# A graph network's edge softmax moved into the walk of its scores, chunk by chunk

## The chip, the cores and the metric

The kernel is one program on one NeuronCore of a Trainium2 chip. The metric is the device time of one execution in microseconds. Before the change it is 26462.38 us, the median of 3 runs (26454.38 to 26467.06).

## The reference

Four graph layers over 12,500 nodes of 64 features and 412,500 edges sorted by target (200,000 in both directions and a loop for each node), each followed by a layer norm of the node table plus the layer's result. The third is the attention layer that the change is about:

```
h_edge = ((atom[src] + bond) @ W).reshape(-1, H, D)          # 2 heads
h_node = (atom @ W).reshape(-1, H, D)
s = einsum('ehd,hd->eh', h_edge, attn_l) + einsum('nhd,hd->nh', h_node, attn_r)[dst]
s = where(s > 0, s, 0.2 * s)
ex = exp(s - segment_max(s, dst)[dst])
alpha = ex / segment_sum(ex, dst)[dst]
h = segment_sum(h_edge * alpha[..., None], dst).mean(axis=1)
h = relu(batch norm of h)
```

Layer one sums `x[src] * edge_weight` by target, layer two is a two-hop graph convolution (16 features in between), layer four a softmax by source over edge weights, whose sums are scattered into 8 tables in HBM.

## The kernel before

Edges are worked in 3328 steps of 128 (one edge per partition). A step's targets lie in one block of 128 nodes; `walk` computes each step's block and its tile of edges. Sums by target are matmuls: VectorE makes a one-hot matrix 128x128 of each edge's lane in its block (`lane_col`), TensorE multiplies it with the edges' rows into PSUM (`sums`), VectorE adds the result to the block's columns of `acc`. W is applied to nodes after the sum, and a score is a dot product of 64-wide rows with `v_rows`, W times the attention vectors.

Every walk is a loop of 104 passes of 32 steps (`BODY`), on each engine, in groups of 4 steps (`GROUP`); engines meet only through semaphores, in the order in which the code of each is written. One core has these walks, in this order:

1. weighted (`sum_by_lane("weighted")`): GpSimd gathers rows of x by an indirect DMA per step (line 630) into a ring of 16 (`rows`), from indices that ScalarE fills for 16 steps at a time (606); ScalarE scales them with the edge weight into `side` (680), VectorE makes the one-hots (706) and adds (759), TensorE multiplies (801).
2. two hop walks, `plain_hist` and `plain_dups`, the same without the scaling, with further VectorE work of their own.
3. `score_walk`: GpSimd gathers rows of `nodes2` (64 features and an inverse norm). SP loads the lanes of 8 steps to all partitions (858, 512 KB) and each step's 128x64 bond rows into `side` (950). VectorE compares the lanes with the partition number (882), TensorE picks the target's part of the score by 4 matmuls with `er` (923), 2 columns each, into `pa`; VectorE adds bond and gathered rows (890), multiplies the inverse norm into the edge weight (892), multiplies with two vectors (896), reduces (901) and adds `pa` (905) into `scratch`. The 905 raises `scored`, on which GpSimd's ring and the next index fill wait. ScalarE's queue spills the summed rows to HBM (962).
4. `edge_softmax`: scores turned to edge order through PE and HBM, the maximum of each target by scans over 3328 elements per partition in both directions (1060, 1061) with the carries between partitions by matmuls (1084, 1104), exp (1123), and back through HBM.
5. heads (`sum_by_lane("heads")`): SP reloads the spilled rows (845), ScalarE scales them for head 0 (691) and GpSimd for head 1 (661), VectorE makes one-hots of one step (751) and adds 130 columns (759), TensorE multiplies (801).
6. batch norm, `before_scatter`, `scatter_walk` (GpSimd scatters with an addition, 1179), `finish`.

Between walks stand blocks of whole-table work; all engines meet at the end of a block. `before_scores` stores `nodes2` (1402) and computes `er` by two products and two reductions of 6272 columns (1393, 1396).

## Time and profile before

| | us |
|---|---|
| median of 3 runs | 26462.38 |
| profiled execution, span from first to last instruction | 26449.6 |
| median less that span | 12.8 |
| weighted walk, from 204.5 | 4300.5 |
| score walk, from 13400.0 | 4268.4 |
| softmax, from 17668.4 | 198.4 |
| heads walk, to 19762.7 | 1895.9 |
| scatter walk, from 19969 | 6269.0 |

No time of the profiled execution as a whole is shown beside its span, so the median of the runs stands for it: the launch and what else lies around the span are in the 12.8 us.
### The profile page before, as it was taken

The numbers are of one execution on the slowest core, as the hardware profiler recorded it, in microseconds if no ns is written. First come the engines' busy times: TensorE is split into PE (matmuls) and PEld (weight loads), VectorE is DVE, ScalarE is ACT, GpSimd is POOL, SyncE is SP. The second block draws the span as 40 slices with busy tenths as digits, with TensorE's granted clock in tenths as the row PEclk, the third lists the DMA queues.
The fourth block names the chain that finished last, engine by engine and source line by source line (L and its number), as shares of the span: only waits on it lengthen the run. The fifth ranks groups of instructions, "written<-read, shape, count | busy, mean of one in ns | idle before, by whom it ended". The sixth has DMA issues, their size and how long they took to land. (4 is left out here: it accounts for less than half of the span.)

```text
span 26449.6 us, 316173 instructions
## 1 busy us (share of the span) xinstructions
PE 12397.0 (47%) x54698; PEld 11580.9 (44%) x54699; DVE 11106.5 (42%) x36910; ACT 3045.2 (12%) x11920; POOL 19467.1 (74%) x20123
## 2 busy tenths in 40 slices
PE   3333333677777533333333333326664444444443
PEld 2333333666666533333333333325554444444442
DVE  2222223555555555555544444458872111111112
ACT  1222221000000000000000000004441111111111
POOL 6777776777777777777757777755546888888885
PEclk6555555555555555555555555557775555555555
DMA  2111111100000122222245545542214555555555
GB/s 36 25 25 25 25 25 22 42 6 6 6 6 6 25 58 58 59 58 58 59 101 129 129 128 129 129 118 59 58 50 78 88 87 86 87 87 87 87 87 96
DMA packets 1862170, 1677.75 MB, mean 63 GB/s; under 512 B 1275672, under 2 KB 1423896, under 8 KB 1861496
## 3 DMA queue, kind: packets, MB, share of 16 engines
q1 hardware_dynamic: 893882, 1172.43, 15.6%
q0 software_dynamic: 908352, 394.20, 15.3%
q10 hardware_dynamic: 59904, 110.78, 1.1%
q14 instruction: 23, 0.19, 0.0%
q8 instruction: 9, 0.15, 0.0%
HBM read 1409.78 MB, written 266.19 MB: 63 GB/s over the span
## 5 line engine op out<-in xcount | busy, mean ns | idle before, releaser
L630 POOL DMA_INDIRECT rows<-hop,idx x6656 | 6549.1, 984 | 2091.3 <-issue 2089.2
L1179 POOL DMA_INDIRECT scattered<-rows,idx x3328 | 5255.9, 1579 | 1163.9 <-issue 885.7
L759 DVE TENSOR_TENSOR acc<-acc,sums 128x16 f32 (+2 forms) x13312 | 2837.0, 213 | 5886.1 <-PE sums L801 4556.0
L801 PE MATMUL sums<-rows,onehot 128*128 128x16 f32 x13312 | 3136.3, 376 | 3915.6 <-DMA rows<-hop,idx 3781.3
L801 PEld LDWEIGHTS sums<-rows,onehot 128*128 128x128 f32 x13312 | 2965.5, 328 | 4201.6 <-DVE acc L759 2595.9
L630 POOL DMA_INDIRECT rows<-in_x,idx x3328 | 3279.3, 985 | 1064.9 <-issue 988.1
L630 POOL DMA_INDIRECT rows<-nodes,idx x3328 | 3245.4, 975 | 1102.5 <-issue 869.9
L1218 PE MATMUL pa<-side,onehot 128*128 128x65 f32 x6656 | 1631.0, 424 | 3190.2 <-ACT side L1264 3189.2
L1218 PEld LDWEIGHTS pa<-side,onehot 128*128 128x128 f32 x6656 | 1487.6, 329 | 3324.1 <-ACT side L1264 1789.0
L801 PE MATMUL sums<-side,onehot 128*128 128x65 f32 x6656 | 1614.6, 421 | 2703.3 <-ACT side L680 2568.3
L923 PE MATMUL pa<-er,onehot 128*128 x6656 | 1549.7, 355 | 2793.2 <-DVE onehot L882 2793.2
L1202 DVE TENSOR_TENSOR onehot<-bcast,src_col 128x512 f32<-128x512 f32 x832 | 576.6, 693 | 5183.4 <-PE pa L1218 5183.4
L923 PEld LDWEIGHTS pa<-er,onehot 128*128 128x128 f32 x6656 | 1482.4, 328 | 2860.6 <-issue 2860.6
L801 PEld LDWEIGHTS sums<-side,onehot 128*128 128x128 f32 x6656 | 1482.2, 328 | 2835.7 <-issue 1890.0
L706 DVE TENSOR_TENSOR onehot<-lanes_free,lane_col 128x512 f32<-128x512 f32 x2498 | 1743.9, 698 | 1021.6 <-issue 594.0
L606 ACT ACTIVATE idx<-src_col 128x16 uint32 (+1 forms) x834 | 179.5, 215 | 13467.3 <-PE sums L801 9024.0
L807 PE MATMUL hist<-bcast,onehot 128*128 128x98 f32 x6656 | 1671.3, 433 | 8.2 <-DVE bcast L742 6.3
L1233 PE MATMUL sums<-xcur,onehot 128*128 x6656 | 1574.0, 418 | 92.7 <-DVE onehot L1197 92.7
L801 PE MATMUL sums<-bcast,onehot 128*128 128x130 f32 x6656 | 1287.5, 360 | 624.0 <-DVE acc L759 603.5
L1233 PEld LDWEIGHTS sums<-xcur,onehot 128*128 128x128 f32 x6656 | 1502.6, 333 | 102.8 <-issue 93.0
L807 PEld LDWEIGHTS hist<-bcast,onehot 128*128 128x128 f32 x6656 | 1514.9, 333 | 14.1 <-DVE bcast L742 12.5
L801 PEld LDWEIGHTS sums<-bcast,onehot 128*128 128x128 f32 x6656 | 1131.3, 257 | 780.1 <-DVE acc L759 751.4
(233 smaller groups left out, 11637.1 us busy)
## 6 DMA issues: line engine op xcount, KB each, us to landing
bcast<-src_rows SPq DMA_DIRECT2D x832, 512.0 KB, 4.6
bcast<-lane SPq DMA_DIRECT2D x832, 512.0 KB, 4.0
summed_edges<-side ACTq DMA_DIRECT2D x416, 260.0 KB, 2.1
rows<-hop,idx POOLq DMA_INDIRECT x6656, 2.4
side<-in_edge_attr SPq DMA_DIRECT2D x3328, 32.0 KB
rows<-summed_edges SPq DMA_DIRECT2D x208, 260.0 KB, 2.7
side<-summed_edges SPq DMA_DIRECT2D x208, 260.0 KB, 2.7
rows<-in_x,idx POOLq DMA_INDIRECT x3328, 2.5
```

The costliest lines, as they stand in the source:

```text
L606: act.activation(idx[:, half * RING:(half + 1) * RING], table[:, at], ACT.Copy).then_inc(s.idx_filled, 1)
L630: pool.indirect_dma_start(out=rows[:, k % RING, 0:width], out_offset=None, in_=table, in_offset=bass.IndirectOffsetOnAxis(ap=idx[:, k:k + ...
L706: nc.vector.tensor_tensor(onehot[:, slot * GROUP:(slot + 1) * GROUP, :], lanes_free[:, :].unsqueeze(1).to_broadcast([P, GROUP, P]), lane_c ...
L759: nc.vector.tensor_tensor(to, to, sums[:, j % SUMS, 0:width], ALU.add).then_inc(s.adds, 1)
L801: nc.tensor.matmul(sums[:, j % SUMS, 0:width], onehot[:, j % (2 * GROUP), :], of, start=True, stop=True).then_inc(s.matmuls, 1)
L807: last = nc.tensor.matmul(hist[:, 0:NB], hist_lo[:, j, :], hist_hi[:, j, :], start=False, stop=False)
L923: last = nc.tensor.matmul(pa[:, at:at + 2], onehot2[:, slot * GROUP + j, :], er[:, bass.ds(blocks_of[(k + j) % RING], 1), :].rearrange("p ...
L1179: pool.indirect_dma_start(out=d.scattered[t], out_offset=bass.IndirectOffsetOnAxis(ap=idx[:, k:k + 1], axis=0), in_=rows[:, k % RING, :], ...
L1202: nc.vector.tensor_tensor(onehot[:, slot * GROUP:(slot + 1) * GROUP, :], bcast[:, half, slot * GROUP * P:(slot + 1) * GROUP * P] .rearrang ...
L1218: last = nc.tensor.matmul(pa[:, slot * 512 + j * FX:slot * 512 + (j + 1) * FX], onehot[:, slot * GROUP + j, :], side[:, slot * GROUP + j, ...
L1233: nc.tensor.matmul(sums[:, slot * GROUP + j, 0:FX], onehot2[:, slot * GROUP + j, :], xcur[:, bass.ds(blocks_of[(k + j) % RING], 1), :].rea ...
```

## The change

`score_walk`, `edge_softmax` and the heads walk become one `attention_walk`. It goes through chunks of 64 steps, 16 slots of 4 steps each. A slot scores group g of chunk c; slots 0 to 6 carry the softmax of chunk c-1; and the heads' sums run 8 slots behind the softmax (`LAG`), so each slot from the 25th on also has a group of heads. The running maximum of the target that straddles two chunks is kept, and its sums are rescaled at the start of a chunk (`straddle`). The first two chunks and the tail stand outside the loop; the loop has 25 passes of 32 slots. `all_slots` gives every engine but GpSimd and SP this order. ScalarE scales the rows for both heads, 8 per slot. Rows of an edge stay in SBUF (`edge_rows`, two chunks in `scratch`), so nothing is spilled.

The dot products of the gathered nodes are made per node: `before_scores` computes four products and reductions, two of them ahead of the store of `nodes2`, whose rows grow from 65 to 67. The dot products of the bonds move to the weighted walk, which loads each step's bond rows on SP into `bond_ring`, multiplies and reduces them on VectorE and stores 128x2x16 scores per 16 steps on ScalarE's queue; the attention walk loads the scores per chunk and, a second time, the bond rows. `lane_col` starts one element into its tile. The clearing of the scatter tables moves from `edge_softmax` to `before_scatter`, and that of `acc` into the first 14 slots.

```diff
+XW = F + 3
+CS = 64
+NG = CS // GROUP
+LAG = 8
...
+    d.nodes2 = dram("nodes2", [NB * P, XW])
+    d.bond_scores = dram("bond_scores", [S // RING, P, 2, RING])
...
+                            if kind == "weighted" and q == RING // GROUP - 1:
+                                half = k // RING
+                                act.wait_ge(s.bond_dotted, i * (BODY // 2) + (8 + RING // 2 * (half + 1)))
+                                act.dma_start(d.bond_scores[bass.ds(i * 2 + half, 1)]
+                                              .rearrange("o p h s -> (o p) h s"),
+                                              bond_out[:, half, :, :]).then_inc(s.bond_stored[half], 16)
...
+                            if kind == "weighted":
+                                q, half, place = k % RING // GROUP, k // RING, k % RING
+                                if place == 0:
+                                    dve.wait_ge(s.bond_stored[half], i * 16 + 16)
+                                dve.wait_ge(s.bond_in[q], i * (2 * 16 * GROUP) + 16 * GROUP * (half + 1))
+                                nc.vector.tensor_tensor(
+                                    dots[:, :, :, :],
+                                    bond_ring[:, place:place + GROUP, :].unsqueeze(2).to_broadcast([P, GROUP, 2, F]),
+                                    v_rows[:, 0:2, :].unsqueeze(1).to_broadcast([P, GROUP, 2, F]),
+                                    ALU.mult).then_inc(s.bond_dotted, 1)
+                                dve.wait_ge(s.bond_dotted, i * (BODY // 2) + (8 + k // 2 + 1))
+                                nc.vector.tensor_reduce(
+                                    bond_out[:, half, :, place:place + GROUP],
+                                    dots[:, :, :, :].rearrange("p s h f -> p h s f"), AX.X,
+                                    ALU.add).then_inc(s.bond_dotted, 1)
...
+                            for c in range(BODY // CHUNK):
+                                if c % 2 == 0:
+                                    tiles_of = tile_numbers(i * BODY + c * CHUNK)
+                                sp.wait_ge(s.bond_dotted, places_free)
+                                sp.reg_add(places_free, places_free, 4)
+                                for j in range(c % 2 * CHUNK, c % 2 * CHUNK + CHUNK):
+                                    sp.dma_start(bond_ring[:, j, :], edge_attr[bass.ds(tiles_of[j] * P, P), :],
+                                                 ).then_inc(s.bond_in[j // GROUP], 16)
...
+        def all_slots(engine, slot):
+            for number in range(2):
+                for g in range(NG):
+                    slot(Chunk(None, number), g, True, number == 1, number == 1 and g >= LAG)
+            with engine.Fori(0, (CHUNKS_ALL - 2) // 2) as i:
+                for number in range(2, 4):
+                    for g in range(NG):
+                        slot(Chunk(i, number), g, True, True, True)
+            for g in range(NG):
+                slot(Chunk(None, CHUNKS_ALL), g, False, True, True)
+            for g in range(LAG):
+                slot(Chunk(None, CHUNKS_ALL + 1), g, False, False, True)
...
+                    def within_rows(chunk):
+                        dve.wait_ge(s.soft_pe, chunk(4, 9))
+                        nc.vector.tensor_scalar(fwd, pb[:, 0:P], 0.2, None, ALU.mult).then_inc(s.soft_dve, 1)
+                        dve.wait_ge(s.soft_dve, chunk(soft_steps, soft_steps + 5))
+                        nc.vector.tensor_tensor(score, pb[:, 0:P], fwd, ALU.max).then_inc(s.soft_dve, 1)
+                        dve.wait_ge(s.soft_dve, chunk(soft_steps, soft_steps + 6))
+                        row_scans(-BIG, -BIG)
...
+                    def slot(chunk, g, scoring, softening, heading):
+                        hc, hg = headed(chunk, g)
...
+                            dve.wait_ge(s.er_ready, chunk(NG, g + 1))
                             nc.vector.tensor_scalar(
-                                onehot2[:, slot * GROUP:(slot + 1) * GROUP, :].rearrange("p s e -> p (s e)"),
-                                bcast2[:, half, slot * GROUP * P:(slot + 1) * GROUP * P], lane_id[:, 0:1], None,
+                                onehot2[:, place * GROUP:(place + 1) * GROUP, :].rearrange("p s e -> p (s e)"),
+                                bcast2[:, half, place * GROUP * P:(place + 1) * GROUP * P], lane_id[:, 0:1], None,
                                 ALU.is_equal).then_inc(s.lane_onehots, 1)
...
+                        if heading:
+                            if hg % (RING // GROUP) == 0:
+                                blocks[0] = block_numbers(mybir.EngineType.DVE, hc(CS, hg * GROUP))
+                            dve.wait_ge(s.head_matmuls, matmuls_due)
+                            dve.reg_add(matmuls_due, matmuls_due, GROUP)
+                            head_onehots(hc(CS, (hg + 1) * GROUP), (hg + 1) % 2)
+                        if scoring:
+                            places = slice(g % 4 * GROUP, g % 4 * GROUP + GROUP)
+                            u = edge_rows[:, chunk.number % 2 * CS + g * GROUP:chunk.number % 2 * CS + (g + 1) * GROUP,
+                                          0:F]
...
                             nc.vector.tensor_tensor(u, u, rows[:, places, 0:F], ALU.add).then_inc(s.edge_sums, 1)
-                            at = bass.ds(i * BODY + k, GROUP)
+                            at = span(chunk(CS, g * GROUP), GROUP)
                             nc.vector.tensor_tensor(w_col[:, at], w_col[:, at],
                                                     rows[:, places, F:FX].rearrange("p s o -> p (s o)"),
                                                     ALU.mult).then_inc(s.edge_sums, 1)
-                            dve.wait_ge(s.edge_sums, ops + 1)
+                            if g == 0:
+                                dve.wait_ge(s.bond_scores_in[chunk.number % 2], chunk.in_pairs(16, 16))
+                            nc.vector.tensor_tensor(to, to, rows[:, places, FX:XW].rearrange("p s h -> p h s"),
...
+                                ALU.add).then_inc(s.scored, GROUP)
+                        if heading:
...
+                            dve.wait_ge(s.head_matmuls, matmuls_due)
+                            for j in range(GROUP):
+                                dve.wait_ge(s.head_adds, adds_due)
+                                dve.reg_add(adds_due, adds_due, 1)
...
+                                to = acc[:, bass.ds(blocks[0][(hg * GROUP + j) % RING], 1), :].rearrange(
+                                    "p o f -> p (o f)")
+                                nc.vector.tensor_tensor(to, to, sums[:, (hg * GROUP + j) % SUMS, 0:2 * FX],
+                                                        ALU.add).then_inc(s.head_adds, 1)
+                        if softening and g == 0:
+                            boundaries(chunk.before(1))
+                            within_rows(chunk.before(1))
+                        if softening and g == 2:
+                            across_rows(chunk.before(1))
+                        if softening and g == 3:
+                            less_maxima(chunk.before(1))
+                    all_slots(dve, slot)
...
+                    def ends_to_row(chunk):
+                        pe.wait_ge(s.soft_dve, chunk(soft_steps, soft_steps + 8))
+                        for c, ends in enumerate((fwd[:, P - 1:P], bwd[:, 0:1], edge_val[:, 4, :], edge_val[:, 5, :])):
+                            last = nc.tensor.matmul(hist[0:1, c * P:(c + 1) * P], ends, ident[:, :],
+                                                    start=True, stop=True)
+                        last.then_inc(s.soft_pe, 1)
...
+                    def slot(chunk, g, scoring, softening, heading):
+                        if softening and g == 0:
+                            turned(chunk.before(1))
+                        if softening and g == 1:
+                            ends_to_row(chunk.before(1))
+                        if softening and g == 3:
+                            carries_to_lanes(chunk.before(1))
+                        if softening and g == 5:
+                            turned_back(chunk.before(1))
+                        if scoring:
+                            if g % (RING // GROUP) == 0:
...
+                        if heading:
+                            hc, hg = headed(chunk, g)
+                            pe.wait_ge(s.scaled, scaled_due)
+                            pe.reg_add(scaled_due, scaled_due, 8)
+                            pe.wait_ge(s.head_onehots, hc(NG, hg + 1))
+                            pe.wait_ge(s.head_adds, adds_due)
+                            pe.reg_add(adds_due, adds_due, GROUP)
+                            for j in range(hg * GROUP, (hg + 1) * GROUP):
+                                nc.tensor.matmul(sums[:, j % SUMS, 0:2 * FX], onehot[:, j % (2 * GROUP), :],
+                                                 pairs[:, j % (2 * GROUP), :],
+                                                 start=True, stop=True).then_inc(s.head_matmuls, 1)
...
+                            act.wait_ge(s.head_matmuls, matmuls_due)
+                            act.reg_add(matmuls_due, matmuls_due, GROUP)
+                            for j in range(GROUP):
+                                step = hg * GROUP + j
+                                for h in range(2):
+                                    nc.scalar.activation(
+                                        pairs[:, step % (2 * GROUP), h * FX:(h + 1) * FX],
+                                        edge_rows[:, hc.number % 2 * CS + step, :], ACT.Copy,
+                                        scale=w_cols[:, hc.number % 2, h, step:step + 1]).then_inc(s.scaled, 1)
...
+                    for c, to in ((0, xcur[:, :, F + 1]), (1, xcur[:, :, F + 2]), (2, er[:, :, 0]), (3, er[:, :, 1])):
                         run(nc.vector.tensor_tensor(spare, feats,
-                                                    v_rows[:, 2 + h, :].unsqueeze(1).to_broadcast([P, NB, F]),
+                                                    v_rows[:, c, :].unsqueeze(1).to_broadcast([P, NB, F]),
                                                     ALU.mult))
-                        run(nc.vector.tensor_reduce(er[:, :, h], spare, AX.X, ALU.add))
+                        run(nc.vector.tensor_reduce(to, spare, AX.X, ALU.add))
+                        if c == 1:
+                            n.vec = run.count
+                    run(nc.vector.memset(edge_rows[:, :, F:FX], 1.0))
+                    run(nc.vector.memset(row_ends, -BIG))
+                    run(nc.vector.memset(from_right, -BIG))
```

On VectorE one group of the score walk was this (in such rows `bcast2` reads `bcast` and `onehot2` `onehot`; ISA and REGISTER_ALU are register and wait instructions):

```order
L882 TENSOR_SCALAR onehot<-bcast,lane_id 128x512 [waits er_ready]
L890 TENSOR_TENSOR side<-side,rows 128x4x64 [waits bond_loaded3,gathered3]
L892 ISA
L892 TENSOR_TENSOR w_col<-w_col,rows 128x4
L895 REGISTER_ALU
L896 TENSOR_TENSOR dots<-side,v_rows 128x512 [waits edge_sums]
L900 REGISTER_ALU
L901 TENSOR_REDUCE dot_sums<-dots 128x8 [waits edge_sums]
L904 REGISTER_ALU [waits edge_sums]
L905 ISA [waits er_ready]
L905 TENSOR_TENSOR scratch<-dot_sums,pa 128x8
```

It is now a slot like this, up to the first of four additions (`scratch<-scratch,rows` is the sum of bond and gathered rows in `edge_rows`, `bcast<-bcast` the scores in `raw`, 1057 the compare, 1033 the heads' one-hots):

```order
L1057 TENSOR_SCALAR onehot<-bcast,lane_id 128x512 [waits er_ready]
L1072 ISA [waits head_matmuls]
L1033 TENSOR_TENSOR onehot<-lanes_free,lane_col_tile 128x512
L1085 TENSOR_TENSOR scratch<-scratch,rows 128x4x64 [waits bond_loaded2,gathered2]
L1087 ISA
L1087 TENSOR_TENSOR w_col<-w_col,rows 128x4
L1092 TENSOR_TENSOR bcast<-bcast,rows 128x2x4
L1094 REGISTER_ALU
L1095 REGISTER_ALU [waits edge_sums]
L1096 TENSOR_TENSOR bcast<-bcast,pa 128x2x4 [waits er_ready]
L1112 ISA [waits head_adds,head_matmuls]
L1115 TENSOR_TENSOR acc<-acc,sums 128x130
```

The product and the reduction (896, 901) are gone, the heads' one-hots stand ahead of the scores, and the additions of 130 columns follow them, the first behind a wait for `head_matmuls`; the next slot's compare stands behind the fourth.

On TensorE one group of the score walk was this:

```order
L920 REGISTER_ALU [waits lane_onehots]
L923 ISA [waits scored]
L923 MATMUL pa<-er,onehot 128x2
L923 ISA
L923 MATMUL pa<-er,onehot 128x2
L923 ISA
L923 MATMUL pa<-er,onehot 128x2
L923 ISA
L923 MATMUL pa<-er,onehot 128x2
```

It is now this, the four matmuls of the heads being the last row:

```order
L1182 ISA [waits scored,lane_onehots]
L1185 MATMUL pa<-er,onehot 128x2
L1185 ISA
L1185 MATMUL pa<-er,onehot 128x2
L1185 ISA
L1185 MATMUL pa<-er,onehot 128x2
L1185 ISA
L1185 MATMUL pa<-er,onehot 128x2
L1193 REGISTER_ALU [waits scaled]
L1197 REGISTER_ALU [waits head_adds,head_onehots]
L1199 MATMUL sums<-bcast,onehot 128x130 x4
```

The heads' matmuls, which had a walk of their own, stand behind the score matmuls of the same slot, and those wait for the compare of that slot (`lane_onehots`). The body of the loop has 700 rows on VectorE and some 420 on TensorE, where the largest body before has about 220 on VectorE.

## Rows read from the trace of the kernel before

**Rows 1.** Page, part 1: busy time of each engine

```profile
PE 12397.0 (47%) x54698; PEld 11580.9 (44%) x54699; DVE 11106.5 (42%) x36910; ACT 3045.2 (12%) x11920; POOL 19467.1 (74%) x20123
```

**Rows 2.** Busy time by stage; columns stand in the first row

```profile
core 0: us, PE busy (x) PEld busy (x) DVE busy (x) ACT busy (x) POOL busy (x), PEclk, DMA share, GB/s
204.50:4505.00 4300.50, 1613.09 (x6650) 1480.88 (x6651) 1266.94 (x4156) 929.75 (x3535) 3279.33 (x3328) 0.50 0.15 25
4637.00:9018.00 4381.00, 3115.74 (x13314) 2909.06 (x13314) 2438.00 (x8320) 44.75 (x208) 3360.01 (x3328) 0.50 0.10 12
9045.00:13248.00 4203.00, 1566.82 (x6651) 1481.47 (x6650) 2289.67 (x10815) 44.75 (x208) 3183.07 (x3322) 0.50 0.24 58
13400.00:17668.40 4268.40, 1549.73 (x6656) 1482.44 (x6656) 2044.90 (x4992) 44.58 (x207) 3245.36 (x3328) 0.50 0.51 129
17668.40:17866.80 198.40, 25.79 (x124) 17.45 (x124) 124.07 (x59) 7.45 (x4) 5.02 (x9) 0.55 0.28 96
17866.80:19762.70 1895.90, 1287.50 (x6656) 1131.34 (x6656) 1536.16 (x6656) 886.36 (x3328) 1030.27 (x3328) 0.78 0.22 58
19969.00:26238.00 6269.00, 3039.21 (x13282) 2895.22 (x13281) 920.58 (x1657) 1034.39 (x4359) 5255.76 (x3328) 0.50 0.55 87
```

**Rows 3.** Groups by line: the gathers of the score walk

```profile
L630 POOL DMA_INDIRECT rows<-nodes,idx x3328 | 3245.4, 975 | 1102.5 <-issue 869.9 <-DVE scratch L905 144.2 <-DVEq L870 88.4
```

**Rows 4.** Timeline in the score walk: start, us, engine, line, operation

```profile
15006.10 0.51 DVE L882 TENSOR_SCALAR onehot<-bcast,lane_id 128x512 f32<-128x512 f32 x1
...
15006.84 1.86 PE L923 MATMUL pa<-er,onehot 128*128 x8 [2.82 <-DVE onehot L882]
...
15010.79 0.16 DVE L905 TENSOR_TENSOR scratch<-dot_sums,pa 128x8 f32 x1 [0.24 <-DVE dot_sums L901]
```

**Rows 5.** Groups by line and shape: VectorE's additions

```profile
L759 DVE TENSOR_TENSOR acc<-acc,sums 128x130 f32 x3328 | 954.6, 287 | 0.0
...
L759 DVE TENSOR_TENSOR acc<-acc,sums 128x65 f32 x3328 | 742.8, 223 | 2751.1 <-PE sums L801 2394.2 <-DVE acc L759 0.4
```

**Rows 6.** Timeline in the weighted walk

```profile
2001.12 0.69 DVE L706 TENSOR_TENSOR onehot<-lanes_free,lane_col 128x512 f32<-128x512 f32 x1
2001.41 1.22 POOL L630 DMA_INDIRECT rows<-in_x,idx  x1 [0.30 <-issue]
...
2002.79 1.94 PE L801 MATMUL sums<-side,onehot 128*128 128x65 f32 x8 [3.05 <-ACT side L680]
...
2004.87 1.32 DVE L759 TENSOR_TENSOR acc<-acc,sums 128x65 f32 x4 [3.06 <-PE sums L801]
...
2007.34 0.69 DVE L706 TENSOR_TENSOR onehot<-lanes_free,lane_col 128x512 f32<-128x512 f32 x1 [1.14 <-issue]
```

**Rows 7.** Timeline in the heads walk, clock low, then high

```profile
17868.33 3.83 PE L801 MATMUL sums<-bcast,onehot 128*128 128x130 f32 x16 [19.12 <-POOL bcast L661]
...
18505.03 1.16 PE L801 MATMUL sums<-bcast,onehot 128*128 128x130 f32 x8 [0.26 <-DVE acc L759]
```

**Rows 8.** Timeline of the softmax stage

```profile
17731.56 7.09 DVE L1060 TENSOR_TENSOR_SCAN acc<-acc,scratch 128x3328 f32<-128x3328 f32 x1
...
17766.37 0.41 DVE L1093 TENSOR_TENSOR_SCAN bcast<-bcast 1x128 f32<-1x128 f32 x1
...
17768.18 2.50 PE L1104 MATMUL pb<-ones,bcast 1*128 1x1 f32 x8 [3.55 <-DVE bcast L1095]
...
17852.39 10.68 DVE L1147 MEMSET acc<- 128x12740 f32 x1 [2.72 <-issue]
```

**Rows 9.** Timeline ahead of the score walk

```profile
13358.85 0.38 SPq L1402 DMA_DIRECT2D nodes<-xcur  x1
...
13379.02 6.69 DVE L1396 TENSOR_REDUCE er<-acc 128x98 f32<-128x6272 f32 x1
13400.00 0.96 POOL L630 DMA_INDIRECT rows<-nodes,idx  x1 [88.42 <-DVEq L870]
```

**Rows 10.** Page, part 3: queue that fetches instructions

```profile
q14 instruction: 23, 0.19, 0.0%
```

609 lines of the change are left out of this document (291 added, 318 removed).

## The prediction

> **What bounds the kernel now.** The totals first [rows 1]: GpSimd is busy for 74% of the span, more than any other engine, and no other engine reaches half. The table by stage says where that holds [rows 2]. In the weighted walk, the two hop walks, the score walk and the scatter walk GpSimd is busy for 76 to 84% of the stage. The rest is the pause of 0.30 us that follows each of its gathers, put down to its own issue; in the score walk 870 of its 1102 us idle are issue, and a gather has a mean of 975 ns [rows 3]. So a step costs 4268.4/3328 = 1.283 us there and a group of four steps 5.13 us, whatever VectorE (48% busy) and TensorE (36%) do. Two stages are not paced by gathers: the softmax between the walks, 198 us, and the heads walk, 1896 us or 0.570 us a step. In the latter VectorE is busy for 81% of the time. These three stages take 13400.0 to 19762.7, 6363 us, and they are what the change rebuilds.
>
> **What goes.** The softmax stage and the heads walk as stages of their own: 2094 us [rows 2]. The spill and the reload of 65-wide rows go too; they lay beside other work and are priced at nothing. If the new walk kept the gathers' pace of 5.13 us a group, almost all of the 2094 us would be saved. I forecast that it does not, because of the order of the work within a slot (a slot is one group of four steps of scoring plus one group of the heads).
>
> **The new slot.** The order excerpts show it. VectorE first compares the lanes (128x512), TensorE then does the four score matmuls and behind them, in the same queue, the four head matmuls, VectorE closes the slot with the four additions of 130 columns, which wait for the head matmuls, and only then turns to the next slot's compare. So one slot is a ring through both engines, and there is no second slot in flight. Its time, all at TensorE's lower clock: the compare 0.51 us, and from its end (15006.61) to the first matmul (15006.84) 0.23 [rows 4]. Eight matmuls, 16 records: 3.83, the row of eight with 130 columns; the four narrow ones alone take 1.86 in the score walk, so half of it, narrow as they are [rows 4, 7]. From the end of the matmuls (2004.73) to the first addition 0.14, and four chained additions of 65 columns 1.32 [rows 6]; 130 columns take 287 ns against 223 [rows 5], so 1.32 + 4 x 0.064 = 1.58. Sum: 0.51 + 0.23 + 3.83 + 0.14 + 1.58 = 6.29 us. What else VectorE does in a slot (heads' one-hots 0.69, the sum with the gathered rows, three small operations, each fourth slot a load of block numbers, seen as an idle of 1.14 before a one-hot [rows 6]) fits in the 3.8 us in which it would wait for TensorE. ScalarE's eight scalings run a slot ahead, and the queues of SP and GpSimd get more time than now, since GpSimd's ring of 16 rows now waits for VectorE. Bounds: 5.9 us if the first addition and the next compare start earlier than these rows show; 6.7 if every addition pays the idle of 0.24 that the row with two waits shows [rows 4] in place of its 0.14.
>
> **The softmax inside.** Each of 52 chunks issues 25 VectorE operations in slots 0, 2 and 3, after the additions, where nothing covers them. Six are scans over 128 or 130 elements at 0.41 [rows 8], eight are 128 wide at about 0.29 (taken from the 130-wide additions [rows 5]), eleven are narrow or copies at 0.16 [rows 4]: 2.5 + 2.3 + 1.8 = 6.6 us. TensorE has the row-end matmuls ahead of slot 1's scores, four of the eight in the 3.83 us row, 1.9, of which 0.5 lies under the compare: 1.4. The three matmuls of the carries are ahead of slot 3's: six records, 1.9 at the chained rate of eight in 2.50 [rows 8], 1.3 unchained at 1.86/8 each [rows 4], less the same 0.5: 0.8. Together 8.8 us a chunk. It may be 4.5 (operations overlapping, TensorE's part hidden) or 13 (each with a wait of 0.24 before it).
>
> **The other edits.** Loops: the loop body on VectorE has some 700 rows in place of at most 220, and on TensorE 420. The fetch queue moved 23 packets in the whole run before [rows 10], so today's loops are not read again. A body that isn't kept costs a wait at each of 25 jumps back. The nearest row is the idle of 2.72 before the first operation of new code [rows 8]: 0 to 68 us, I take 2 x 25 = 50, as the body is three times the largest of now. Weighted walk: a product (0.69, as the one-hots [rows 6]) and a reduction for each of 832 groups. VectorE is busy there for 1267 of 4300 us [rows 2] and idle for 3.06 before its additions [rows 6], so they are hidden from the walk. But a gather that starts at 2001.41 under a one-hot takes 1.22 in place of 0.94 [rows 6], and the product is another operation with two SBUF inputs. Now 0.28 of such a stretch is at most one per group; the product follows the one-hot directly, and the next gather starts 1.25 later, so most products fall between two gathers. Bounds 0 and 150 us, taken at 50. The bond loads (3328 of 32 KB on SP) use a DMA share that is 0.15 in this stage and 0.51 in the score walk at the same pace [rows 2]: nothing. If that cover were gone it would show as TensorE waiting, not as a longer gather. Ahead of the walk: the store of the node table waits for two products and two reductions of 6.69 each, 27 us, and it is the store that ends last there (issued 13358.85, walk at 13400.0, the last reduction done at 13385.7 [rows 9]): +27. The table clearing moves beside VectorE work of more length before the scatter walk; the clearing of the sums (10.7 us [rows 8]) goes under the first slots. Both nothing.
>
> The Trainium skill, "SBUF — State Buffer", section Who interferes with whom, says that a VectorE instruction with two SBUF inputs contends with a GpSimd instruction that reads SBUF, and that the loser fully blocks. Taken at its worst, a whole product per group, that would be 832 x 0.69 = 574 us in the weighted walk. The rows show parts of it only, 0.28 here.
>
> **The sum.** Slots with scoring and heads: 8 + 50 x 16 = 808, x 6.29 = 5082. The first 24 slots score alone at the gathers' pace: 123. The last 24 have no scoring, and TensorE can be a group ahead: VectorE's 0.69 + 1.58, 2.4 x 24 = 58. Softmax 52 x 8.8 = 458. Loop 50. Total 5771 against 6363: 592 less. Net 592 - 27 - 50 = 515 less. The profiled execution has a span of 26449.6, and the median of the runs is 12.8 above it. 26449.6 - 515 + 12.8 = 25947, rounded to **25,950 us**.
>
> **Rivals.** (B) The walk keeps the gathers' pace, because TensorE gets its higher clock. At that clock eight records take 1.16 [rows 7], sixteen about 2.2, the slot 0.51 + 0.23 + 2.2 + 0.14 + 1.58 = 4.66 and with a softmax of some 7.5/16 about 5.1, which is the gathers' 5.13. Then 808 slots take 4145 in place of 5540 with their softmax, and the time is about 24,560. For it: the heads walk is at a mean granted clock of 0.78. Against it: both hop walks, the first of them with TensorE busy for 71%, and the scatter walk stay at 0.50 throughout [rows 2]; the new slot is narrow matmuls half of its burst, and idle for 2.4 of 6.3 us. The Trainium skill, "TensorE: Matmul & The Clock Gate", Part 1, has the clock released by sustained activity; by that rule a ring with TensorE at work in most of it could be released, and the time would be that of B. (C) Slower than now: the long loop bodies are fetched again piece by piece and the engines outrun the fetch. Place: VectorE's loop of 32 slots. Price: 2.72 per wait [rows 8]. It decides from 515 us on, which is 20.6 us in each of 25 passes, eight waits in a pass beside the one in the sum; with one wait in every second slot, 16 x 2.72 x 25 = 1088, the time is 26,990. The Trainium skill, "Runtime: NRT & Kernel Launch", section Instruction fetch mechanics, says that prefetch is sequential and mostly hidden, and that a taken branch outside the window stalls; by it only the jumps cost, and how much no run here shows. (D) The change does less than it says, for instance a gather wait that stays: the order shows the heads within the score slots, so this has next to no chance.
>
> **Chances.** Ring at the lower clock 0.83, B 0.10 (most of it between the two, since a clock that rises for part of the time gives part of it), C 0.05, a ring so much dearer that the gain is within the noise 0.02. Own range of the ring: the slot's bounds are -315 and +330 us, softmax -220 and +220, weighted walk -50 and +100; taken together about 25,600 to 26,330. I give 25,580 to 26,350. A measurement of this kernel tells 0.2%, 53 us, from no change. Faster 0.92, same 0.02, slower 0.06.
>
> **What would show it.** Right: the new walk lasts about 5770 us; GpSimd's idle in it ends on VectorE's scores, not on issue; VectorE's additions wait for the head matmuls, one slot is 6.3 us, and slots 0, 2 and 3 of sixteen are longer by two to three us; clock 0.50; more packets on the fetch queue. Wrong: gathers 1.28 us apart in the walk, a clock above 0.6 (B), VectorE idle on issue inside a pass (C), or a weighted walk longer than 4450.

## The result and the profile after

The changed kernel takes 25885.6 us (median of 4 runs, 25881.8 to 25896.2) against 26464.2 before (median of 4 runs, the three named above and one more): ratio 0.978, 95% interval 0.977 to 0.980, 579 us less. The prediction said 25,950. The profiled execution has a span of 25880.0 us, 569.6 less than the one before; this is the difference that the sum further below adds up.

The profile page of the changed kernel, parts 1 and 3, answers to [rows 1, 10]:

```profile
PE 12890.0 (50%) x55406; PEld 11991.7 (46%) x55407; DVE 11198.2 (43%) x36562; ACT 3866.6 (15%) x15454; POOL 18537.3 (72%) x16795
...
q14 instruction: 501, 4.10, 0.1%
```

Busy time by stage, same columns as [rows 2]: weighted walk, first and second hop walk (each from its first gather to its last), the new attention walk to its last addition, scatter walk:

```profile
203.90:4545.40 4341.50, 1610.63 (x6640) 1478.36 (x6640) 2339.66 (x5813) 928.51 (x3530) 3327.64 (x3327) 0.50 0.26 51
4682.70:9068.20 4385.50, 3110.44 (x13288) 2902.84 (x13288) 2431.97 (x8306) 44.53 (x207) 3371.69 (x3327) 0.50 0.09 12
9095.60:13338.50 4242.90, 1565.23 (x6648) 1480.01 (x6648) 2293.78 (x10791) 44.54 (x207) 3229.03 (x3328) 0.50 0.22 58
13523.90:19188.30 5664.40, 3356.31 (x14144) 3045.58 (x14144) 2683.24 (x9687) 1755.25 (x7073) 3237.30 (x3328) 0.50 0.34 80
19395.50:25667.30 6271.80, 3038.83 (x13281) 2894.21 (x13280) 924.81 (x1657) 1038.65 (x4359) 5257.53 (x3327) 0.50 0.53 87
```

The attention walk takes 5664 us where the three stages took 6363. Its GpSimd is busy for 57%, and the group of its gathers shows that most of the idle time now ends on the score sum of line 1096, not on issue:

```profile
L664 POOL DMA_INDIRECT rows<-nodes,idx x3328 | 3237.3, 973 | 2439.6 <-DVE bcast L1096 1496.3 <-issue 831.2 <-DVEq L947 112.1
```

One slot in the timeline, from its lane compare (L1057) through the score matmuls (L1185), the head matmuls (L1199) and the score sum (L1096) to the four additions (L1115). What follows at 15019.97 is the first scan of the softmax:

```profile
15013.84 0.48 DVE L1057 TENSOR_SCALAR onehot<-bcast,lane_id 128x512 f32<-128x512 f32 x1
...
15014.47 1.86 PE L1185 MATMUL pa<-er,onehot 128*128 x8 [2.33 <-DVE onehot L1057]
...
15016.19 2.08 PE L1199 MATMUL sums<-bcast,onehot 128*128 128x130 f32 x8
15016.44 0.16 DVE L1096 TENSOR_TENSOR bcast<-bcast,pa 128x8 f32<-128x8 f32 x1 [1.03 <-PE pa L1185]
...
15018.43 0.29 DVE L1115 TENSOR_TENSOR acc<-acc,sums 128x130 f32 x1 [1.83 <-PE sums L1199]
...
15019.76 0.29 DVE L1115 TENSOR_TENSOR acc<-acc,sums 128x130 f32 x1 [0.15 <-DVE acc L1115]
...
15019.97 0.41 DVE L988 TENSOR_TENSOR_SCAN scratch<-scratch 1x130 f32<-1x130 f32 x1
```

TensorE waits 2.33 us for the compare, VectorE then 1.83 us for the head matmuls: each engine stands still while the other works, which is what a ring looks like. The parts are compare 0.48, gap 0.15, matmuls 3.80 (14.47 to 18.27), gap 0.16, additions 1.54 (to the start of what follows): 6.13 us. The starts of all 832 compares give the lengths of the slots by their place in the chunk of sixteen:

| slot of 16 | 0 | 1 | 2 | 3 | 4 | 5 to 14 | 15 |
|---|---|---|---|---|---|---|---|
| mean us | 8.45 | 7.44 | 7.85 | 8.88 | 6.46 | 6.14 to 6.31 | 7.55 |

The median is 6.143. Slot 15 is 6.14 in one chunk and about 9.1 in the next, at the jump back of the loop, of which 25 passes have 24. VectorE's waits show there 68.3 us on issue before the compare, in 24 pieces of 2.85 each (the last number is the longest):

```profile
DVE onehot L1057 <- issue: 68.3, 24, 3.0
```

### The profile page after: what moved, and what is told of

Read it like the earlier page. It is cut to its first block and busy times, and to the rows that moved or that the text cites. A ratio compares the mean times of both kernels' runs of the same rounds, so it can differ in the third digit from the quotient of the medians.

```text
span 25880.0 us, 312150 instructions
## 1 busy us (share of the span) xinstructions
PE 12890.0 (50%) x55406; PEld 11991.7 (46%) x55407; DVE 11198.2 (43%) x36562; ACT 3866.6 (15%) x15454; POOL 18537.3 (72%) x16795
## 5 line engine op out<-in xcount | busy, mean ns | idle before, releaser
L776 DVE TENSOR_TENSOR acc<-acc,sums 128x16 f32 (+1 forms) x9984 | 1884.6, 189 | 4846.8 <-PE sums L813 3543.4
L1185 PE MATMUL pa<-er,onehot 128*128 x6656 | 1549.6, 355 | 1974.8 <-DVE onehot L1057 1965.5
L1185 PEld LDWEIGHTS pa<-er,onehot 128*128 128x128 f32 x6656 | 1481.7, 327 | 2219.2 <-issue 2218.3
L716 DVE TENSOR_TENSOR onehot<-lanes_free,lane_col_tile 128x512 f32<-128x512 f32 x2497 | 1745.2, 699 | 1024.4 <-issue 605.5
L1252 ACT ACTIVATE bcast<-scratch 128x65 f32<-128x65 f32 x6656 | 1662.5, 335 | 1061.2 <-PE sums L1199 1055.1
L1115 DVE TENSOR_TENSOR acc<-acc,sums 128x130 f32 x3328 | 968.8, 291 | 1855.5 <-PE sums L1199 1466.9
L1199 PE MATMUL sums<-bcast,onehot 128*128 128x130 f32 x6656 | 1725.2, 440 | 30.3 <-ACT bcast L1252 21.4
```

The source lines that it names most:

```text
L716: nc.vector.tensor_tensor(onehot[:, slot * GROUP:(slot + 1) * GROUP, :], lanes_free[:, :].unsqueeze(1).to_broadcast([P, GROUP, P]), lane_c ...
L776: nc.vector.tensor_tensor(to, to, sums[:, j % SUMS, 0:width], ALU.add).then_inc(s.adds, 1)
L1115: nc.vector.tensor_tensor(to, to, sums[:, (hg * GROUP + j) % SUMS, 0:2 * FX], ALU.add).then_inc(s.head_adds, 1)
L1185: last = nc.tensor.matmul(pa[:, at:at + 2], onehot2[:, g % 2 * GROUP + j, :], er[:, bass.ds(blocks[0][(g * GROUP + j) % RING], 1), :] .rea ...
L1199: nc.tensor.matmul(sums[:, j % SUMS, 0:2 * FX], onehot[:, j % (2 * GROUP), :], pairs[:, j % (2 * GROUP), :], start=True, stop=True).then_i ...
L1252: nc.scalar.activation(pairs[:, step % (2 * GROUP), h * FX:(h + 1) * FX], edge_rows[:, hc.number % 2 * CS + step, :], ACT.Copy, scale=w_co ...
```

## The experiments

Two questions stood open: whether the order of the work in the slot is really what keeps the walk from the gathers' pace, and what lengthened the gathers in the walks before, where the second hop walk lost 41 us without an edit of its own. Every kernel is the changed kernel with one edit, unless said otherwise. Ratios are to the kernel before on the same chip; its median on the chips of these runs is 26464 to 26479 us, so some 15 us between two rows of the table may be the chip's. Lengths of walks and counts of gathers come from one profiled execution of each kernel. In e3 and e4 the bonds' part of the scores is missing or a different one, so these two kernels compute other results and serve for timing alone.

| run | median us | ratio (95%) |
|---|---|---|
| the change | 25885.6 | 0.978 (0.977 to 0.980) |
| e1_compare_ahead | 24643.4 | 0.931 (0.929 to 0.933) |
| e2_heads_first | 25139.7 | 0.949 (0.947 to 0.951) |
| e9_heads_first_fill_last | 24838.1 | 0.939 (0.937 to 0.940) |
| e3_no_products | 25869.2 | 0.977 (0.976 to 0.979) |
| e4_one_operand | 25857.5 | 0.977 (0.975 to 0.978) |
| e5_lanes_in_psum | 25395.8 | 0.959 (0.957 to 0.961) |
| b3_ahead_and_psum | 24025.0 | 0.907 (0.906 to 0.909) |
| e6_before_shifted | 26482.0 | 1.000 (0.999 to 1.001) |
| e7_unshifted | 25856.6 | 0.977 (0.975 to 0.978) |
| e8_shift_two | 25895.4 | 0.978 (0.977 to 0.980) |
| e10_longer_tile | 25894.6 | 0.978 (0.977 to 0.980) |

**The ring opened on VectorE.** The additions (with the rescaling of `acc` ahead of a chunk's first ones) move into a function `additions`, which is kept back and called behind the compare of the next slot:

```
                                ALU.is_equal).then_inc(s.lane_onehots, 1)
+                        if pending:
+                            pending.pop()()
...
-                            dve.wait_ge(s.head_matmuls, matmuls_due)
-                            for j in range(GROUP):
...
+                            pending.append(lambda: additions(hc, hg))
+                            if g == NG - 1 and chunk.number % 2 == 1 or not scoring:
+                                pending.pop()()
```

> VectorE does the lane compare of the next slot ahead of the four additions of this one (except at the last slot of each pass); nothing else differs. Ring theory (a slot of 6.14 us is compare, eight matmuls and four additions one after the other): TensorE's next score matmuls start at the end of the head matmuls, a slot needs 3.8 to 4.1 us, less than the gathers' 5.13, so the walk of 5664 us becomes gather-paced at 832 x 5.13 to 5.3 plus some 100 for its ends: 4370 to 4510, total 24,600 to 24,750. Rival 1 (the order does not matter, the slot is set by the sum of all work of VectorE and TensorE on shared buffers): no change, 25,886. Rival 2 (the softmax stays uncovered, since the gathers cannot make up for its bursts): walk some 450 longer than by the ring theory, total 25,050 to 25,200. Clock: 0.50 in the walk; if TensorE's larger busy share raises it, it shows here.

The walk falls from 5664 to 4386 us, within the forecast, and so does the total. Its timeline on TensorE and VectorE:

```profile
14955.54 2.08 PE L1208 MATMUL sums<-bcast,onehot 128*128 128x130 f32 x8
...
14955.92 0.49 DVE L1078 TENSOR_SCALAR onehot<-bcast,lane_id 128x512 f32<-128x512 f32 x1
...
14957.42 1.71 PE L1194 MATMUL pa<-er,onehot 128*128 x8
...
14957.78 0.29 DVE L1066 TENSOR_TENSOR acc<-acc,sums 128x130 f32 x1 [1.38 <-PE sums L1208]
...
14958.98 2.08 PE L1208 MATMUL sums<-bcast,onehot 128*128 128x130 f32 x8
```

The compare of 14955.92 runs while the head matmuls do, and the next score matmuls follow these at 14957.42, ahead of the additions. From one head burst to the next it is 3.44 us here, less than the gathers' 5.13. By the groups and the windows GpSimd is the pacer again, its idle 918 of 1127 us issue, and the granted clock stays 0.50 with TensorE busy for 76%:

```profile
L664 POOL DMA_INDIRECT rows<-nodes,idx x3328 | 3285.7, 987 | 1126.8 <-issue 918.4 <-DVEq L947 112.6 <-DVE bcast L1119 95.7
```

```profile
13538.60:17933.00 4394.40, 3318.76 (x14144) 3046.48 (x14144) 2726.61 (x9690) 1755.42 (x7073) 3285.71 (x3328) 0.50 0.42 103
```

So the order cost 1278 us of the walk, and the softmax's bursts disappear in the slack of the gathers' ring of 16 rows. Both rivals fall. The total gains 1242: the second hop walk, on which this edit does not bear, is 27 us longer than in the change, a point taken up below.

**The ring opened on TensorE.** `slot` on TensorE has its `if heading:` block ahead of its `if scoring:` block.

> TensorE issues the four head matmuls of a slot ahead of its four score matmuls; VectorE's order is that of the change. Ring theory: the head matmuls leave the ring (they run while VectorE adds and compares), which becomes compare 0.40, wait 0.15, score matmuls 1.86, score sum 0.2, additions 1.54, together 4.2 us, again less than the gathers' 5.13: walk 4400 to 4700 (here the row-end matmuls come ahead of both), total 24,600 to 24,950. Rival 1 (the order does not matter): 25,886. Rival 2 (softmax uncovered): 25,050 to 25,200.

Half a miss: the bare slot came out at 4.37 us as worked out (4.2), but the total is 25,140, 190 above the forecast's end. The walk takes 4877 us, where at most 4700 was forecast. Slots 4, 8 and 12 last 8.12, 7.02 and 6.46 us. The waits of that walk (13530 to 17800) name ScalarE, whose scalings TensorE now wants first (line 1185 is the head matmuls there, 1252 the scalings):

```profile
PE sums L1185 <- ACT bcast L1252: 639.7, 188, 6.6
```

The next run, e9, keeps this order on TensorE and moves ScalarE's index fill, which waits for the last slot's scores, behind the slot's scalings:

```
-                        if g % 4 == 0 and (scoring or softening and g == 0) and not first:
-                            act.wait_ge(s.scored, chunk(CS, RING + g * GROUP))
-                            fill_idx(act, src_col, span(chunk(CS, g * GROUP + RING), RING), (g // 4 + 1) % 2)
...
                                        scale=w_cols[:, hc.number % 2, h, step:step + 1]).then_inc(s.scaled, 1)
+                        if g % 4 == 0 and (scoring or softening and g == 0) and not first:
+                            act.wait_ge(s.scored, chunk(CS, RING + g * GROUP))
+                            fill_idx(act, src_col, span(chunk(CS, g * GROUP + RING), RING), (g // 4 + 1) % 2)
```

> TensorE's head matmuls first (as in the run of that name, 25,140), and on ScalarE the fill of the gather indices behind the slot's eight scalings. Theory: that run fell short of the gathers' pace because every fourth slot ScalarE's fill waits for the scores of the slot before, and the scalings behind it, which TensorE now wants first, come late (slots 0, 8 and 12 of sixteen last 7.8, 7.0 and 6.5 us, others 4.37). Then slots 8 and 12 fall to 4.4 and slot 0 by about 2: 6.7 us a chunk, 51 chunks, -340, total 24,800; slot 4, where the exponentials stand ahead of the scalings, stays at 8.1. Rival (these slots are longer for VectorE's load of block numbers, which falls in the same slots): no change, 25,140.

302 us less than e2, of which the attention walk gives 254 (4877 to 4623) and walks ahead of it, which the edit leaves alone, most of the rest: the walk moved less than the 340 that were forecast. Slots 8 and 12 fell to 5.20 and 4.46, slot 0 from 7.82 to 6.78 (about 2 were forecast), slot 4 stayed at 8.13. The place of the fill in ScalarE's queue held slots 8 and 12; the rival (block numbers, loaded in the same slots) falls for them. What keeps slot 0 at 6.78 is open. The kernel stays behind e1, whose slots 0 to 4 take 26.8 us together: here they take 36.7, where the gathers of five groups take 25.7.

**What stretches a gather.** First the bond products, left out or with one operand:

```
-                                nc.vector.tensor_tensor(
-                                    dots[:, :, :, :],
...
-                                    v_rows[:, 0:2, :].unsqueeze(1).to_broadcast([P, GROUP, 2, F]),
-                                    ALU.mult).then_inc(s.bond_dotted, 1)
+                                dve.sem_inc(s.bond_dotted, 1)
```

That is e3, which does the same to the reduction; e4 has in its place

```
+                                nc.vector.tensor_scalar(
+                                    dots[:, :, :, :],
...
+                                    0.5, None, ALU.mult).then_inc(s.bond_dotted, 1)
```

> Leaves out the bond products and their reductions in the weighted walk (the sums that they would give are zero); the bond loads and the stores stay. If the products stretch the gathers there (273 gathers that start under one have a mean of 1222 ns in place of 944): weighted walk 4341.6 back to about 4292, -49, total 25,837. Rival (the 49 us are a matter of where one-hots and gathers fall in time, as the +41 in the second hop walk, where nothing was changed): weighted walk stays within 15 us of 4342. For the hop walks (+12, +41): if what precedes them sets their alignment, they move here by tens of us although nothing in them is changed; if the shifted lane table is the cause, they stay.

> The bond product in the weighted walk reads one operand of SBUF (a product with the constant 0.5 in place of the weights' rows), same shape and count. If a VectorE operation with two operands in SBUF is what stretches a gather: a gather that starts under it takes 0.94, and the weighted walk is about 4295, total 25,840. Rival (any VectorE operation of that length stretches it): gathers under it at 1.22 and the weighted walk at about 4342, total 25,886.

From its first gather to its last the weighted walk takes 4341.6 us in the change, 4303.0 in e3 and 4297.5 in e4 (4292.4 before). So the product costs about 39 to 44 of the 49 us; in the kernels that keep it as it is this walk takes 4331 to 4353. The totals fell by 16 and 28 us only, against 49 and 46 forecast, as the second hop walk was longer here (4266 and 4272), although nothing in it was changed.

How a gather is stretched can be read from e4:

```profile
2080.73 0.42 DVE L745 TENSOR_SCALAR dots<-onehot 128x512 f32<-128x512 f32 x1
2080.78 1.18 POOL L664 DMA_INDIRECT rows<-in_x,idx  x1 [0.30 <-issue]
...
2081.18 0.69 DVE L750 TENSOR_REDUCE bond_out<-dots 128x8 f32<-128x512 f32 x1
```

This product has one operand in SBUF, beside a constant, and still stretches a gather: 0.94 us was forecast for gathers under it, and the 103 that start under it have a mean of 1072 ns, up to 1204. So that forecast missed, though the walk's length came out. e4 gains because its product is shorter (0.42 us for 0.69) and fewer gathers start under it (103 for 274).

In these traces a stretched gather ends 0.82 us after the operation of VectorE under which it started: here 2081.96, and the product ends at 2081.15. This holds within 0.02 us for every gather that starts at least 0.1 us behind the start of a one-hot, a product or a lane compare and 0.13 before its end, in the weighted walks of the kernel before (564 gathers under one-hots), of the change and of e4 (33 under the product), and in the score walk before under the compare of line 882 (385), whose one wide operand is in SBUF, beside one number per partition. So a gather's extra time is what was left of the operation less 0.12 us, and a longer operation costs more. A reduction, with one operand in SBUF too, stretches nothing: the 597 gathers that start under one in the change have a mean of 944 ns.

The clean test keeps all lengths and puts one operand in PSUM:

```
+        other_ps, lanes_ps = pb[:, 2 * P:3 * P], pb[:, 3 * P:4 * P]
...
+                    nc.vector.tensor_copy(lanes_ps, lanes_free[:, :]).then_inc(s.copied_ps, 1)
...
+                    nc.vector.tensor_copy(other_ps, other).then_inc(s.copied_ps, 1)
...
-                            lanes_free[:, :].unsqueeze(1).to_broadcast([P, GROUP, P]),
+                            lanes_ps.unsqueeze(1).to_broadcast([P, GROUP, P]),
```

`pb` is a PSUM bank that these walks don't use; `other` is `v_rows` in the weighted walk and `earlier` in the hop walks, and their lines read `other_ps` in the same way.

> The change, with the lane numbers (and the bond weights' rows in the weighted walk, and the mask of earlier lanes in the second hop walk) copied once to PSUM at the head of each of the first three walks, so that the one-hots, the bond products and the twin counts read one operand from SBUF and one from PSUM. The attention walk is as in the change. If only a VectorE operation with two operands in SBUF stretches a gather: gathers have a mean of 944 to 950 ns in all three walks in place of 1000, 1013 and 971, a step 1.249 us, so weighted 4342 to 4157, first hop 4386 to 4160, second 4243 to 4160: -494, total 25,390; and the difference between the second hop walk of before and of the change disappears with the stretch. Rival (any operand from SBUF, or the write of the one-hots into SBUF, stretches it): no change, 25,886. Second rival (reading PSUM makes VectorE's operations longer or makes them wait for TensorE's writes): the one-hots longer than 0.69 us, the gathers short all the same, since VectorE has idle time.

490 us less than the change, as forecast to 6 us. The three walks give 512 where 494 were forecast; the attention walk and the stages around it take some 20 more, so the closeness of the total is in part luck. The groups of the weighted walk and of the second hop walk, then VectorE's products in the first:

```profile
L666 POOL DMA_INDIRECT rows<-in_x,idx x3328 | 3139.8, 943 | 1064.2 <-issue 891.9 <-PE sums L820 122.2 <-ACT idx L632 50.2
...
L666 POOL DMA_INDIRECT rows<-hop,idx x3328 | 3139.8, 943 | 1040.3 <-issue 1038.7 <-PE sums L820 1.5
...
L751 DVE TENSOR_TENSOR dots<-onehot,pb 128x512 f32<-128x512 f32 x819 | 554.9, 678 | 1.7 <-DMA onehot<-in_edge_attr 1.7
```

VectorE's product is as long as before (678 ns, 689 in the change), and the gathers have a mean of 943 ns in place of 1000, 1013 and 971, with not one above 1.0 us: all three walks take 4153 us. An operation of the same length that reads one operand from PSUM does not hold up a gather. The expectation's condition, two operands in SBUF, is too narrow: operations with one wide operand are among those that stopped stretching gathers, as the 128x98 operations of the first hop walk (mean of the gathers under them 1017 ns in the change, 943 here, where that operand comes from PSUM). What the one-hots still read from SBUF, the lane table, does no harm.

**Both together.** e1 and the lanes in PSUM in all four walks; the softmax's row ends move to the other bank, so that the lanes share theirs with no other engine:

```
+                    walk_lanes = hist[:, 0:P]
...
-                            last = nc.tensor.matmul(hist[0:1, c * P:(c + 1) * P], ends, ident[:, :],
+                            last = nc.tensor.matmul(pb[0:1, c * P:(c + 1) * P], ends, ident[:, :],
```

> The compare ahead of the additions (as in the run of that name) and the lane numbers in PSUM in all four walks; in the attention walk the row ends go through the other bank, so that the lanes have one of their own. From the run with the compare ahead (24,643): the three walks before give 4338 + 4375 + 4270 less 3 x 4160, -503, the attention walk's gathers fall from 987 to about 955 (the sum of bond and gathered rows still has two operands in SBUF), -107: 24,030. Rival (the attention walk is then limited by the ring's engines, not by the gathers): -503 alone, 24,140. If the two-operand theory is wrong: 24,643.

24025.0 us, against 24,030 forecast, and 7.2% below the change. Two misses offset each other in this: the three walks give 523 us, not 503, and the attention walk 80, not 107. Its gathers' mean is 963 ns (955 was forecast), and of the 413 above 1.0 us half (211) start under the lane compare, which the expectation had left out, and 88 under the sum of bond and gathered rows. This is the fastest of all kernels here, and every walk of it goes at the pace of GpSimd's own instructions.

**The second hop walk.** The change also makes the lane table's tile two elements longer and begins the table one element into it.

```
-  lane_col = sb("lane_col_tile", [P, S + BODY + 2], I16)[:, 1:S + BODY + 1]
+  lane_col = sb("lane_col", [P, S + BODY], I16)
```

This is e7. e8 has `[:, 2:S + BODY + 2]` in place of the slice, e10 has `[:, 0:S + BODY]`, and e6 is the kernel before with the line of the change.

> The kernel before, with the lane table begun one 16-bit element later, as the change has it. If the shift is what makes the second hop walk 41 us longer: it lasts about 4243 in place of 4202 here, total +41 to +60. If it is a matter of where one-hots and gathers fall in time: any value from 4200 to 4290, and the one-hots' own durations stay at 692 to 710 ns.

> The change, with the lane table begun where the kernel before has it. If the shift is the cause: second hop walk about 4202, first about 4373, total 25,835. If alignment in time is the cause: the second hop walk stays within 4240 to 4290 as in the four variants run so far, or anywhere between, and the total within 40 us of 25,886.

> The change, with the lane table begun two 16-bit elements (4 bytes) into its tile in place of one. If it is the odd element (2 bytes off) that lengthens the second hop walk: it lasts 4202 as in the two kernels with the table at the start of its tile, total 25,855. If any other start of the one-hots in time will do: a value between 4220 and 4290, total 25,870 to 25,920.

> The change, with the lane table at the start of its tile, and the tile still two elements longer, so that all tiles behind it lie where the change has them. If what lengthens the second hop walk is where the lane table begins: 4202 as in the two kernels with the table at the start. If it is where the tiles behind it lie: a value between 4224 and 4290, as in all kernels with the longer tile.

First to last gather the second hop walk takes 4201.9 (before), 4224.4 (e6), 4242.9 (the change), 4202.8 (e7), 4257.9 (e8) and 4242.2 (e10). The same window of 4142 us (9096 to 13238) in e7 and e10, which differ in the length of the tile alone:

```profile
L664 POOL DMA_INDIRECT rows<-hop,idx x3280 | 3143.5, 958 | 999.7 <-issue 999.1 <-PE sums L813 0.6
```

```profile
L664 POOL DMA_INDIRECT rows<-hop,idx x3247 | 3150.6, 970 | 1015.6 <-issue 1014.7 <-PE sums L813 0.9
```

My two theories both missed. It is not the table's start: e8 and e10 have it elsewhere than the change and are as slow. And the second hop walk of e7 is back at the 4202 of before to within 1 us, with the same longer weighted walk ahead of it as in the change. What fits is the tile's length, 4 bytes, by which every tile behind it moves: 39 us between e7 and e10. The totals bear this out: all four times of e7 (25851 to 25866) lie below all of e10 (25879 to 25897) and of the change, although the kernel before is slower on the chip of e7 (26479 against 26469 on that of e10).

Its size is less certain. e1 and e2 change nothing ahead of the attention walk, and their second hop walks take 4270 and 4286, 27 and 43 us more than in the change; from one execution or chip to the next the walk with the longer tile thus varies by as much as the effect, and the 4266 and 4272 of e3 and e4 are no sign that it depends on the work ahead. For the same reason the 22 us of e6 are not shown to come from the tile: its total is within 4 us of the kernel before. What varies is how many gathers start under an operation of VectorE and are held up: 288 of the 3328 take more than 1.0 us in e7, 267 in the kernel before, 432 in e10, 448 in the change and 544 in e2, while the others have a mean of 945 ns in each of the first four. With the lanes in PSUM all of it is gone. By what step 4 bytes of placement change that number stays open.

## Why the prediction was right, and where it was off

- **The ring, not the gathers, sets the walk.** Shown by e1: one operation moved ahead, and the walk is back at the gathers' pace. The slot was forecast at 6.29 and is 6.14. Matmuls (3.83 and 3.80) and the gap ahead of the additions (0.14 and 0.16) held; the gap from compare to matmul is 0.15, not the 0.23 of [rows 4], the compare 0.48, not 0.51, and the next compare starts 0.08 before the last addition ends, so 1.58 is 1.54. 808 slots at 0.147 less: -119 us. The mechanism is the one forecast, and this term was sized 2% too high.
- **The softmax inside.** Slots 0 to 4 are together 8.36 us longer than five plain ones, against 8.8: 418 us in 50 chunks. Of the other two one costs nothing, as it lies in the first 24 slots at the gathers' pace, and one falls into the tail, some 8 more; 458 was forecast for 52. Slots 0, 2 and 3 carry VectorE's operations and slot 1 TensorE's row ends (+1.3, forecast 1.4).
- **The loop.** 2.9 us above a plain slot at each of the 24 jumps back, 70 us in place of 50. The row of 2.72 [rows 8], taken as the upper end, was the price itself. The body is fetched anew in each pass (478 more packets, 19 a pass), but only the jump is paid for: apart from its loads of block numbers VectorE has no other such idle. The Trainium skill, "Runtime: NRT & Kernel Launch", Instruction fetch mechanics, says that prefetch runs in sequence and is mostly hidden, and that a taken branch outside the window stalls; the trace agrees with both, with no such idle inside a pass and 2.85 us at the jump.
- **Ends of the walk.** 6 us of lead not counted, the first 24 slots 119 (123), the last 24 heads 69 (58). The remaining 11 us are small excesses of slots 8, 12 and 13 over the plain slot. All of it: 5664 against 5771, so 107 of gain more than forecast.
- **Weighted walk.** +49 us, forecast +50. That the product stretches gathers was right (e3, e5): 273 of the 832 products had a gather start under them, mean 1222 ns in place of 944; most fell between two gathers, as argued. These stretches add up to 76 us; 27 come back, since fewer gathers start under the one-hots (572 for 755), a term that the forecast did not have. Its reason, two inputs in SBUF, is part of the truth: e4's product with one input stretches gathers too. Held up until the end of the operation is what the prediction's worst case assumed, but it counted a whole product per group (574 us), and few gathers start where one begins. The Trainium skill, "SBUF — State Buffer", Who interferes with whom, says that a VectorE instruction with at most one SBUF input, outside the 2-port perf modes, does not contend with GpSimd. e5 agrees, 943 ns, and so do the reductions, 944; the compares and e4's product, which have one SBUF input and stretch gathers, agree only if they ran in such a mode, which no run here shows.
- **Ahead of the walk.** +25 us (160.7 to 185.4 between the last gather of one walk and the first of the next), forecast +27.
- **The step that missed** is the list of the other edits: it priced the hop walks at nothing, and they became 12 and 41 us longer. The 12 are no more than what the first hop walk varies by (4375 to 4388 among the changed kernels that leave its operands alone). The longer lane table was in the diff and not weighed. The loss hides half of the walk's extra gain: that the total came within 64 us is in part luck, as two errors of 107 and 53 us went against each other.
- The sum of it: walk -698.3, weighted +49.2, hop walks +53.4, ahead of the walk +24.7, scatter walk +4.5, the rest -3.1: -569.6, against -515.
- **Rival B** needed TensorE's higher clock. It stayed at 0.50 in the new walk, with TensorE busy for 59%, and also in e1 and b3, with 76 and 77%; the release by sustained activity that the prediction cites for this rival did not come. The gathers' pace was to be had without it, by the order alone. **Rival C** would have needed eight such waits a pass; there is one.

## What to carry to other kernels

When two engines hand work to each other within a step, write down what the first instruction of the next step waits for in its own queue: an operation that closes a step and waits for the other engine should stand behind the one that opens the next. Here the two buffers for that were all there, and the order alone cost 1278 us. Where GpSimd's transfers set the pace, look at what VectorE reads meanwhile, and keep constant operands in an idle PSUM bank. Count the gathers that start under VectorE's long operations: not their mean, but how many are held up, and until when, is what a walk pays. Read the length of untouched stages too, in more than one execution: one of them moved by 41 us here, and by up to 43 more with nothing changed in it or ahead of it.

## What the runs showed of the hardware

- A gather of 128 rows took 943 ns with VectorE's one-hots, products and masks reading SBUF once and PSUM once, and up to 1472 ns (mean of those starting under a product 1222) with both operands in SBUF; over the three walks that is 512 us of 25,886.
- A gather that started under such an operation ended 0.82 us after the operation did (564 of 564 under the one-hots of the weighted walk before, within 0.02 us). So did one under a compare or a product with a constant that had one wide operand in SBUF (385 in the score walk before, 33 in e4); none of 597 under a reduction was stretched, mean 944 ns.
- VectorE's 128x512 operation took as long with an operand in PSUM (678 ns) as with both in SBUF (689 ns).
- A jump back over a loop body of some 700 VectorE rows cost 2.85 us, 24 times in 25 passes.
- With 4 bytes more in one SBUF tile an untouched walk took 4242 us for 4203 (e10 and e7, one profiled execution of each), 432 of its gathers above 1.0 us for 288.
